# Output products spread evenly over the slots, and both layer norms' scaling on GpSimd

## The edit

- The output product of the previous group is spread with two heads in each of the eight slots, beginning with slot 0; before, slot 0 had none and slots 5 and 6 had three. The last group begins in slot 0 too.
- The subtraction of the mean and the multiplication by the reciprocal deviation, for the context and latents (four instructions of 128 x 128) and for the tokens (two), are on GpSimd, straight behind the instruction that makes the reciprocal deviation. For the context this is in slot 3; before, that reciprocal was made in slot 2 and the scaling was on VectorE in slot 4. For the tokens it is in slot 0, ahead of the scaling of slot 1's probabilities; before, it was on VectorE in slot 1.
- The statistics of the context are taken in two halves, in slots 1 and 2. The mask of the next group goes from slot 3 to slot 4.
- The maximum of the router's logits and its index are taken from PSUM, without a copy to SBUF.

```diff
 
-HEADS_OF_SLOT = {1: (0, 2), 2: (2, 4), 3: (4, 6), 4: (6, 8), 5: (8, 11), 6: (11, 14), 7: (14, 16)}
-HEADS_OF_SLOT_LAST = {1: (0, 4), 2: (4, 8), 3: (8, 11), 4: (11, 14), 5: (14, 16)}
+HEADS_OF_SLOT = {i: (2 * i, 2 * i + 2) for i in range(HALVES)}
+HEADS_OF_SLOT_LAST = {0: (0, 3), 1: (3, 6), 2: (6, 8), 3: (8, 11), 4: (11, 14), 5: (14, 16)}
 assert ROWS % P == 0 and CAP <= 512 and NG % 2 == 0
...
         xn_t = sb("xn_t", [P, TC, P])
-        logits = sb("logits", [P, TC, E])
         top = sb("top", [P, TC, 8])
...
 
+            def ln_normalise(n, p):
+                pool.wait_ge(rstd_step, n * 2 + 2)
+                apart(pool)
+                for b in range(GB):
+                    ins = pool.tensor_scalar(tok[:, p, b], tok[:, p, b], moments[:, b, 0:1], rstd[:, b:b + 1],
+                                             ALU.subtract, ALU.mult)
+                ins.then_inc(normed_done, 1)
+
             def ln_gain(n, p):
...
             ln_rstd(0)
+            ln_normalise(0, 0)
             pool.wait_ge(in_affine, 4 * 16)
...
             ln_rstd(1)
+            ln_normalise(1, 1)
             ln_gain(1, 1)
...
                 pool.tensor_copy(xn[:, p, :, D], token_f[:, bass.ds(n * TC, TC)]).then_inc(xn_done, 1)
+
+            def token_norm(n, p):
+                pool.wait_ge(t_rstd_step, n * 2 + 2)
+                apart(pool)
+                for c in range(TC):
+                    pool.tensor_scalar(xn[:, p, c, 0:D], x1[:, p, c], t_moments[:, c, 0:1], t_rstd[:, c:c + 1],
+                                       ALU.subtract, ALU.mult).then_inc(xn_done, 1)
 
...
                         number_tokens(g - 2, p)
-                    if ln and i == 2:
+                        token_norm(g - 2, p)
+                    if ln and i == 3:
                         ln_rstd(g + 2)
+                        ln_normalise(g + 2, p)
                     if more and i == 1:
...
                         number_tokens(g - 1, 1 - p)
+                        token_norm(g - 1, 1 - p)
                     if tail and i == 7:
...
             number_tokens(NG - 1, 1)
+            token_norm(NG - 1, 1)
             scatter(NG - 2, 0, 1)
...
         def _(dve):
+            def ln_stats_of(n, p, loads, batches):
+                dve.wait_ge(in_tok[p], loads * 48)
+                for b in batches:
+                    dve.bn_stats(stats[:, b], tok[:, p, b]).then_inc(stats_step, 1)
+
             def ln_stats(n, p, loads):
-                dve.wait_ge(in_tok[p], loads * 48)
-                for b in range(GB):
-                    dve.bn_stats(stats[:, b], tok[:, p, b]).then_inc(stats_step, 1)
+                ln_stats_of(n, p, loads, range(GB // 2, GB))
                 dve.wait_ge(stats_step, n * 2 * GB + GB)
-                if not isinstance(n, int):
+                if not (isinstance(n, int) and n == 0):
+                    dve.wait_ge(normed_done, n)
                     apart(dve)
...
                     dve.bn_aggr(moments[:, b], stats[:, b]).then_inc(stats_step, 1)
-
-            def ln_normalise(n, p):
-                dve.wait_ge(rstd_step, n * 2 + 2)
-                for b in range(GB):
-                    ins = dve.tensor_scalar(tok[:, p, b], tok[:, p, b], moments[:, b, 0:1], rstd[:, b:b + 1],
-                                            ALU.subtract, ALU.mult)
-                ins.then_inc(normed_done, 1)
 
...
 
+            ln_stats_of(0, 0, 1, range(GB // 2))
             ln_stats(0, 0, 1)
...
             group_mask(0, 0)
-            ln_normalise(0, 0)
             for k in range(4):
...
             copy_xt(0, 0, r_bank)
+            ln_stats_of(1, 1, 1, range(GB // 2))
             ln_stats(1, 1, 1)
...
             dve.tensor_copy(gate_t[:], r_bank[:, 0:E]).then_inc(gate_copied, 1)
-            ln_normalise(1, 1)
 
...
                 dve.wait_ge(t_stats_step, n * 2 * TC + TC)
+                if not (isinstance(n, int) and n == 0):
+                    dve.wait_ge(xn_done, n * (TC + 1))
                 apart(dve)
...
 
-            def token_norm(n, p):
-                dve.wait_ge(t_rstd_step, n * 2 + 2)
-                dve.wait_ge(xn_free, n + 1)
-                for c in range(TC):
-                    dve.tensor_scalar(xn[:, p, c, 0:D], x1[:, p, c], t_moments[:, c, 0:1], t_rstd[:, c:c + 1],
-                                      ALU.subtract, ALU.mult).then_inc(xn_done, 1)
-
-            ROUTE = 6
+            ROUTE = 5
+
+            def logits(c):
+                return r_bank[:, c * E:(c + 1) * E]
 
...
                 dve.wait_ge(logits_done, n + 1)
-                step(dve.tensor_copy(flat(logits[:]), r_bank[:, 0:TC * E]))
                 apart(dve)
-                step(*(dve.max(top[:, c], logits[:, c]) for c in range(TC)))
+                step(*(dve.max(top[:, c], logits(c)) for c in range(TC)))
                 dve.tensor_tensor(gap[:], top[:, :, 1], top[:, :, 0], ALU.subtract).then_inc(gap_done, 1)
-                step(*(dve.max_index(top_i[:, c], top[:, c], logits[:, c]) for c in range(TC)))
+                step(*(dve.max_index(top_i[:, c], top[:, c], logits(c)) for c in range(TC)))
                 step(dve.tensor_copy(choice[:].rearrange("p (c k) -> p c k", k=TOP_K), top_i[:, :, 0:TOP_K]))
...
                         px_rest(u - 2, p if i >= 2 else 1 - p, (i - 2) % HALVES)
-                    if tail and i == 1:
-                        token_norm(g - 2, p)
                     if start and i < 4:
...
                         residual(g - 1, 1 - p, NG // 2 - 1)
-                    if not more and i == 7:
-                        token_norm(g - 1, 1 - p)
+                    if ln and i == 1:
+                        ln_stats_of(g + 2, p, h + 2, range(GB // 2))
                     if ln and i == 2:
                         ln_stats(g + 2, p, h + 2)
-                    if more and i == 3:
+                    if more and i == 4:
                         group_mask(g + 1, 1 - p)
...
                         route(g - 2)
-                    if ln and i == 4:
-                        ln_normalise(g + 2, p)
                     if tail and i == 5:
...
                 weights_rest(t)
-            token_norm(NG - 1, 1)
             weights_rest(5)
```

## The computation

```python
x = x + tanh(g_xattn[0]) * xattn(ctx_1024, layernorm(x), mask, g1, b1, g2, b2, Wq, Wkv, Wout)
x = x + tanh(g_ffn[0]) * moe(layernorm(x), gate_w, wi_gate, wi_up, wo)

# in xattn: layer norms with gain and shift of ctx and of the latents, q, k, v in 16 heads,
weight = einsum('bhld,bhnd->bhln', q * scale, k * scale)     # masked, softmax over n
out = einsum('bhln,bhnd->bhld', softmax(weight), v) @ Wout
# in moe:
router_logits = x_flat @ gate_w.T
top_k_probs, top_k_idx = top_k(softmax(router_logits), 2)    # then normalised to sum 1
# per choice k: position of each token within its expert by cumsum, kept if below the capacity,
gate = silu(disp @ wi_gate); up = disp @ wi_up; expert_out = (gate * up) @ wo
```

## Baseline

| | before |
|---|---|
| time, median of 3 (lowest to highest) | 425.81 us (423.97 to 426.35) |
| profiled execution, its time | 426.82 us |
| profiled execution, its span | 425.0 us |
| TensorE matmul busy | 379.5 us, 89% |
| ScalarE busy | 298.9 us, 70% |
| VectorE busy | 289.6 us, 68% |
| GpSimd busy | 229.1 us, 54% |
| mean granted TensorE clock | 0.958 of full speed |
| chain that ended last | TensorE 69%, VectorE 10%, GpSimd 6%, issue 5%, DMA 4%, ScalarE 3% |

### One profiled run, no edit

One profiled execution on the slowest core, in us unless ns is written; L12 is line 12 of the kernel. 1 busy time (PEld: TensorE's weight loads), 2 busy tenths in 40 slices (PEclk: granted clock), 3 DMA queues, 4 the chain that ended last, 5 costly groups with the idle time before them and its releaser, 6 DMA issues.

```text
span 425.0 us, 8811 instructions
## 1 busy us (share of the span) xinstructions
PE 379.5 (89%) x2769; PEld 348.1 (82%) x2769; DVE 289.6 (68%) x803; ACT 298.9 (70%) x962; POOL 229.1 (54%) x297
## 2 busy tenths in 40 slices
PE   3989899999999999999999999787899999999800
PEld 3879779889889989989989978685699999999800
DVE  2424866678878878878877676867845665666546
ACT  3367888788888888888888877654756666666531
POOL 5333453525576566665664452635234777777761
PEclk9998999999999999999999999996889999999965
DMA  6995000004102121121031030054501121220076
GB/s 190 214 179 174 28 2 0 27 0 113 39 31 83 39 68 43 37 81 42 0 98 30 7 107 12 14 162 131 170 10 31 56 54 58 60 61 27 24 221 197
DMA packets 48293, 31.06 MB, mean 73 GB/s; under 512 B 3037, under 2 KB 45291, under 8 KB 48256
## 3 DMA queue, kind: packets, MB, share of 16 engines
q1 hardware_dynamic: 42480, 24.82, 22.7%
q0 software_dynamic: 2304, 4.20, 2.8%
q10 hardware_dynamic: 3472, 1.58, 1.3%
HBM read 18.51 MB, written 12.62 MB: 73 GB/s over the span
## 4 chain that ended last, share of the span: by engine, by line
PE 69%; DVE 10%; POOL 6%; issue 5%; DMA 4%; ACT 3%; SPq 1%; DVEq 0%; POOLq 0%
PE q L831 13%; PE pxb L831 12%; PE sc L912 11%; PE yb L831 11%; PE sc L831 7%; PE tr L921 5%; DVE px L1162 3%; POOL probs L521 3%; PE sc L908 1%; DVE neg_max L1204 1%; DMA y_late<-ye,row_i 1%; PE rb L1111 1%; DMA wkv_sb<-in_L_xattn_Wkv_dram 1%; ACT probs L700 1%; DVE part L1431 1%
## 5 line engine op out<-in xcount | busy, mean ns | idle before, releaser
L700 ACT ACTIVATE probs<-sc,neg_max 128x128 f32<-128x128 f32 x256 | 90.7, 367 | 32.0 <-DVE neg_max L1204 30.6
L521 POOL TENSOR_TENSOR probs<-probs,rsums 128x512 f32<-128x512 f32 x64 | 66.8, 1044 | 51.0 <-DVE rsums L1209 50.9
L912 PE MATMUL sc<-XT,q 128*128 128x128 f32 x512 | 68.5, 277 | 0.0
L831 PE MATMUL pxb<-probs_t,X 128*128 128x512 f32 x192 | 60.3, 422 | 4.0 <-DVE px L1162 3.9
L912 PEld LDWEIGHTS sc<-XT,q 128*128 128x128 f32 x512 | 63.6, 195 | 0.1
L831 PE MATMUL q<-lat_t,A 128*128 128x256 f32 x360 | 59.0, 302 | 1.9 <-DVE lat_t L1162 1.9
L1204 DVE TENSOR_REDUCE neg_max<-sc 128x4 f32<-128x512 f32 x64 | 44.2, 691 | 23.9 <-PE sc L912 18.7
L831 PE MATMUL yb<-px,Bw 128*128 128x256 f32 x384 | 55.3, 285 | 0.2 <-DVE px L1162 0.2
L1383 DVE TENSOR_TENSOR hid_full<-silu,q 128x320 f32<-128x320 f32 x64 | 31.1, 486 | 33.9 <-ACT silu L796 33.9
L1162 DVE TENSOR_TENSOR probs_t<-tr,probs_t 128x512 fp32r<-128x512 f32 x64 | 43.8, 685 | 14.7 <-ACT probs_t L708 14.0
L796 ACT ACTIVATE silu<-sc 128x320 f32<-128x320 f32 x64 | 28.1, 439 | 34.9 <-PE q L831 34.8
(11 more groups left out here) (187 smaller groups left out, 736.2 us busy)
## 6 DMA issues: line engine op xcount, KB each, us to landing
x_slots<-empty SPq DMA_DIRECT2D x1, 2580.0 KB, 22.4
xe<-x_slots SPq DMA_DIRECT2D x8, 322.5 KB, 3.2
y_tokens<-empty SPq DMA_DIRECT2D x1, 2048.0 KB, 27.3
ew_early<-in_L_ffn_wi_gate_dram SPq DMA_DIRECT2D x5, 256.0 KB, 2.7
ew_early<-in_L_ffn_wi_up_dram SPq DMA_DIRECT2D x5, 256.0 KB, 3.5
ew_early<-in_L_ffn_wo_dram SPq DMA_DIRECT2D x5, 256.0 KB, 3.8
tok<-in_ctx_dram SPq DMA_DIRECT2D x8, 128.0 KB
tok<-in_x_dram SPq DMA_DIRECT2D x8, 128.0 KB
```

Source lines behind the costliest of these rows:

```text
L521: pool.tensor_tensor(probs[:, i % 2], probs[:, i % 2], rsums[:, i % 2].unsqueeze(2).broadcast_to((P, PAIRS, P)), ALU.mult).then_inc(norm_d ...
L700: act.activation(probs[:, r, j], sc_bank[r][:, j * P:(j + 1) * P], ACT.Exp, bias=neg_max[:, r, j:j + 1], accum_out=sums[:, r, j:j + 1]).th ...
L831: mm = pe.matmul(o, w(a), v(b), start=start and t == 0, stop=stop and t == 2, **kw)
L912: mm = pe.matmul(s[:, j], flat(q[:, p, b, h:h + 2]), XT[:, p, b], start=False, stop=j == PAIRS - 1, skip_group_check=True)
```

## Expected

TensorE was taken to set the pace, except where the chain passes GpSimd once per group. About +1.7 us in six groups, plus 1 us less 0.15 us for the last group and scatter chain, gave 427.8 us, range 422.5 to 433.

## Measured

Run time went up by 4.4%.

| | before | after |
|---|---|---|
| time, median | 424.89 us (423.13 to 426.35, 4 runs) | 444.8 us (440.75 to 449.55, 4 runs) |
| ratio to before, 95% interval | | 1.0444 (1.0401 to 1.0487) |
| span of the profiled execution | 425.0 us | 447.7 us |
| mean granted TensorE clock | 0.958 | 0.937 |
| GpSimd busy | 229.1 us | 266.4 us |

The kernel is 20 us slower. Its span stands 22.7 us over that of before.

What follows compares the result with a forecast made beforehand.

Steps and rivals of the forecast that it cites:

- The price of a scaling: On GpSimd, a 128-element scaling was put at 0.45 us, between 0.23 us for two elements and 1.03 for 512.
- The step that failed most: In the third slot, nearly all of the 0.9 us for two token scalings on GpSimd becomes a longer TensorE wait.
- The sum: Per group +0.25 - 0.72 - 0.15 + 0.9 = +0.3 us, in six groups about +1.7 us.
- the fifth that was taken: VectorE loses some 3 us per group but is idle over a fifth of the time: perhaps 0.15 us of waits.
- The heads two by two: Two heads move into the first slot, which grows by 0.25 us; the later two slots shrink by 0.72 us together.
- The context scalings: Four scalings on GpSimd, 1.8 us, come where it has some 2 us of room and should just fit.
- The last group and the tail: The last group and the scatter chain behind it add 1 us, less 0.15 us for the dropped copy of the logits.
- Before the first group: Nothing moves there, as the transposes of the tokens came 2.7 us after these were ready.
- The other side: VectorE waits vanish, GpSimd's scaling stays hidden under first-slot heads: group 30.2 us, kernel 421 us; chance of faster 0.27.

## Review

### Why the prediction was wrong

The prediction was 427.8 us with a range from 422.5 to 433; the measured time is 444.8 us. The direction and the place were right, the size was not. The main cause of the outcome is the pair of token scalings on GpSimd ahead of the probabilities' scaling: putting that pair alone back on VectorE brought 444.8 us to 424.88, and moving that pair alone in the kernel before brought 424.58 us to 443.95.

**The price of a scaling.** It was sized by drawing a line between GpSimd instructions of 2 and 512 elements, 0.45 us for 128 elements. The sixteen token scalings took 0.80 us each, the thirty-two of the context 0.80 us too. On VectorE the context's had taken 0.34. The line went through instructions of other kinds: a constant added to two elements, and a product of two tensors. The form used here, with two operands per partition, stood in GpSimd's rows at four elements only (0.34 us), so its price at 128 was open, and the range should have held twice the estimate. The Trainium skill, "GPSIMD Engine Reference", section "Engine selection", advises VectorE for elementwise work and calls one-input operations on GpSimd roughly line-rate. This trace agrees with the advice, but not with the rate, 0.80 us against 0.34 us for one input of 128 x 128, and the measurement decides. This error alone would have stayed inside the range: 1.6 us in place of 0.9 adds 0.7 us in each of six groups, about 432 us in all.

**The step that failed most: a wait was priced at its own length.** The sum took 0.9 us for the two scalings and said that nearly all of it becomes a longer wait in the third slot, slot 2. The wait of the transposes' weight loads there went from 0.28 us to 2.03, and in four of the five steady groups the granted clock then went from 1.00 to 0.50 for some two to four microseconds. Slot 2 lost 0.6 us by it (6.25 us against 5.63 with the clock held up), and slot 3, which has no wait for GpSimd, took 5.15 us in place of 4.15. With eight useless matmuls put into the wait the transposes began no sooner, but the clock stayed up, a group took 32.5 us in place of 34.0, and the kernel 438.22 us. About half of the 3.0 us that such a group lost was a cost that the sum had no term for, and it came from TensorE idling in a kernel that TensorE bounds.

The clock is not the whole miss, as 438.22 us is still above the range. In the trace with the clock held up the five steady groups lose 6.9 us together, where the sum had 1.7, and the last group and what follows it 5.4 us, where it had 0.85.

**The sum.** Its terms make +0.28 us in a group and some +2.5 us in all, which from 425.81 us gives 428.4 and not 427.8. It counted six groups, but the pair of token scalings is in five steady groups and in the last, which had its own term. VectorE was idle for 18 to 20% of the steady groups, a little less than the fifth that was taken. None of this decides the outcome.

**The heads two by two.** The prediction gave +0.25 us in the first slot and -0.72 in the two later ones that had three heads. The first was right (slot 0 took 3.82 us against 3.58). Slots 5 and 6 gave back 0.45 us together (4.16 to 4.06, 3.95 to 3.60). The rest, 0.27 us, is about the size of a wait of 0.25 us for GpSimd that slot 5 has after the change; that this is the reason was not tested. All parts but the token scalings together bring a group from 31.0 to 30.8 us, which does not show in the kernel: 424.88 against 424.58 us, ratio 0.9989 (0.9958 to 1.002).

**The context scalings.** They were said to take 1.8 us and to fit. They take 3.1 us, in TensorE's slots 4 and 5, and fit nearly. GpSimd's row of them after the change, and the wait of TensorE's weight loads behind them:

```profile
178.22 3.13 POOL L499 TENSOR_SCALAR tok<-tok,moments,rstd 128x128 f32<-128x128 f32 x4 [0.21 <-POOL rstd L493]
```

```profile
182.41 0.42 PEld L941 LDWEIGHTS tr<-ident,probs 128*128 128x128 f32 x4 [0.25 <-POOL probs L530]
```

**The last group and the tail.** An estimated 1 us, less 0.15 us for a dropped copy. ScalarE copies the finished output product once in each group; in the profiled execution after the change the seventh and the eighth of these copies came 26.8 and 20.9 us behind their forerunners, in place of 21.4 and 17.7. That is 8.5 us lost in the last group and its end, with a wait of 3.0 us for GpSimd, and 1.1 us more behind it. The granted clock was below 1.00 from 268 to 276 us and again from 294 to 300. With eight useless matmuls in the third slot of each of these groups the clock stayed up until 302 us, 1.2 us were left of that wait, and the same two distances were 24.1 and 19.4 us: 4.3 us lost in place of 8.5. So at most about half went with the lower clock here. The execution that lost 8.5 us was the longest of the four, at 449.55 us. In the kernel before with the token scalings alone on GpSimd, profiled at 444.06 us, the clock did not fall in the last group, and the loss there was 3.4 us. So 8.5 us is the most that was seen. The last group takes its own variance step in slot 6 beside that of an older group in slot 0, and so passes such a place twice.

**Before the first group.** Nothing was to move there, and the first copy of the output product came at 90.2 us against 90.3.

**The other side.** That GpSimd's scaling would stay hidden under the heads moved to the first slot did not come about: those heads are issued in slot 0, the wait is in slot 2, and they cannot be kept for it. TensorE's waits for VectorE's low parts did vanish, 1.5 us in all between 95 and 262 us before and none after, but with everything except the token scalings in place a group won only 0.2 us.

### What to carry to other kernels

Before work goes to an engine that is idle half the time, look at where in its order it lands: here the same 1.6 us of GpSimd work made four of five steady groups 3.0 us longer when it stood ahead of an instruction that the bounding engine waits for. One place later it fell into waits of GpSimd that were there anyway, and a steady group took 30.8 us, as with the work on VectorE. The whole kernel still took 428.79 us with it there, against 424.88, as the last group and the chain behind it do not hide it. Price a wait of nearly two microseconds on TensorE by its length, and then look at the granted clock behind it; here the lower clock doubled the bill where it came. And take the price of an instruction from a row of the same operation with the same kinds of operands, or widen the range.

### What the runs showed of the hardware

- In the five steady groups of the profiled execution after the change, TensorE waited 1.83, 1.84, 1.83, 1.83 and 1.76 us between dense stretches. Behind the first four the granted clock went to 0.50, behind the last it did not. In the kernel before with the token scalings alone on GpSimd the waits were 1.84, 1.86, 1.86, 1.84 and 1.79 us, again with the clock kept in the fifth only, and it was also kept behind one of 1.77 us in the last group. Whether the length of the wait decides, or where it falls, is not shown.
- The executions of after differ in the mean granted clock: 0.957 at 440.75 us, 0.951 at 443.74, 0.952 at 445.85, 0.937 at 449.55. With the wait in the third slot filled the four times lay within 437.9 to 439.18 us.
- GpSimd's scaling of 128 x 128 fp32 with two per-partition operands takes 0.80 us; its product of two 128 x 512 tensors takes 1.04 us. The length of a row does not price an instruction of another kind.
- VectorE's own pair of token scalings had taken 1.57 us before when GpSimd's 512-element subtraction ran beside it (160.90 and 161.07 us are their starts), and 0.59 us in the group that has no such subtraction. VectorE finished them late, but nobody waited: TensorE needs them in slot 3. That the two engines held each other up is argued from these two numbers, not tested.
